# A macaron block with routed experts: routed rows padded to units of 128 in place of 256, four experts to a block

## The chip, the cores and the metric

The kernel runs on one core of one Trainium2 chip. The metric is the device time of one execution in microseconds (us), a median over runs. The engines are TensorE (PE, with its weight loads as PEld), VectorE (DVE), ScalarE (ACT), GpSimd (POOL) and SyncE (SP). Each runs its own instruction stream in order and waits for the others through semaphores. A sequencer ahead of each engine handles waits, register work and the issue of transfers; the profile does not count that as busy time of the engine.

## What is computed

8192 tokens of width 128 (32 sequences of 256) pass three residual steps: half a mixture-of-experts layer, attention, and half a mixture-of-experts layer again, each on layer-normalised input.

```python
x = x + 0.5 * ffn(layernorm(x)); x = x + attn(layernorm(x)); x = x + 0.5 * ffn(layernorm(x))
# ffn: E, K, HID = 8, 2, 512
logits = xf @ gate_w + gate_b
top_w, top_i = top_k(logits, K);  gw = softmax(top_w)
combine = (gw[:, :, None] * one_hot(top_i, E)).sum(axis=1)
for e in range(E):
    h = gelu(xf @ w1[e] + b1[e])
    out = out + combine[:, e:e + 1] * (h @ w2[e] + b2[e])
out = out + gelu(xf @ ws1 + bs1) @ ws2 + bs2          # shared expert, all tokens
```

Every token meets the shared expert and, in effect, two of eight routed ones. Attention has 16 heads; its softmax is over an 8 x 8 matrix of features of a head, not over positions, so it needs one 128 x 128 matrix per sequence.

## The kernel before

**Chunks, groups and passes.** The tokens are eight chunks of 1024. The kernel has four layers of work in its own counting: layer 0 and 1 are the first mixture for chunks 0 to 3 and 4 to 7, layer 2 and 3 the second mixture for the same. A pass (layer L, chunk s) normalises a chunk, computes its gate, ranks the tokens of each expert, and scatters every token twice (16 indirect DMAs of GpSimd, L522) into slots of DRAM, sorted by expert. Passes of layers 2 and 3 first gather and add the results of layers 0 and 1 (16 indirect DMAs, L536, then `combine_choice`, L1034) and run attention. Layers 4 and 5 in the code only gather, add and store. Scatters and gathers stand in GpSimd's queue in the order of the table `SENDS`.

**Groups and units.** Routing is closed per group of two or four chunks (`GROUPS`, six of them). In a group the rows of each expert are padded to a multiple of `UNIT` rows; `table` (L967, VectorE) builds at run time which expert and which row each unit has. The number of units is fixed in advance as the most that can occur, `RT = (2 t - 8) // UNIT + 8` for t tokens: 23 for 2048 tokens and 39 for 4096 at `UNIT` 256. `NB`, the blocks of a group, is that over `UNITS` (units in a block), rounded up: 12, 12, 20, 20, 12, 12, in sum 88.

**Blocks.** A block is 512 rows. It is a shared one (`"S"`, all rows by the shared expert; 32 of them) or a routed one (`"R"`, `UNITS` units with an expert each). The list `ORDER` sets their order: four shared, R0, four shared, R1, R2, eight shared, eight shared, R3, R4, R5, eight shared; 120 blocks.

**What a block is made of.** SyncE loads it five steps ahead into one of four slots (`load_block`, L371): one transposing DMA for a shared block (L380), one per unit for a routed block (L389), each after a look-up of its row (`look_up`, L328). PE does `up` (L636): for each of four hidden chunks and each unit three matmuls (bf16 high and low parts), whose columns are the unit's rows. ScalarE applies Gelu per hidden chunk and unit (L778), VectorE splits the result into high and low parts (L1094, two halves), PE does `down` (L652): a bias matmul per unit and, for four hidden chunks and four tiles of 128 rows, three matmuls. A routed result is copied (L787) and stored to DRAM (L396); a shared one is added to x by VectorE.

The expert of a unit is known at run time only. PE and ScalarE read it into a register with a table load (L329), one per unit, and address the weights with it:

```python
def expert_of(n):
    return [look_up(pe, etab, unit_of(n, h), SH) for h in range(UNITS)]      # routed blocks
# up, for each hidden chunk j, unit h with expert e:
pe.matmul(bank[:, own], at_expert(w1h, e, cols), xT[:, slot, 0, own], ...)   # L647
pe.matmul(bank[:, own], at_expert(w1h, e, cols), xT[:, slot, 1, own], ...)   # L648
pe.matmul(bank[:, own], at_expert(w1l, e, cols), xT[:, slot, 0, own], ...)   # L649
# down, for each j and tile t with e = es[t // tiles]:
pe.matmul(bank[:, t, :], gh, at_expert(w2h, e, cols), ...)                   # L671, L672 with w2l, L673 with gl
```

**Order.** Step n of the main loop holds, on PE, `up(n+2)`, passes' parts of half-step 2n, `down(n+1)`, parts of half-step 2n+1. The other engines follow the same steps. Which part of which pass stands at which half-step is the table `START` (one start per layer and chunk) plus the offsets in `PLANS`. All of it is written out by hand; no scheduler moves anything.

Of the kernel before, what the change touches and what calls it, by code (L numbers as in the profile page):

```python
# [24 lines left out]
CHUNK = TILES * P  # L25
BT = 4
BLOCK = BT * P
UT = 2
UNIT = UT * P
UNITS = BT // UT  # L30
RING = 4
# [11 lines left out]
         ("R", 5), ("S", 3, 0, 8))  # L43


START = ((-14, -9, -2, 4), (10, 18, 26, 34), (42, 55, 74, 87), (114, 127, 140, 153), (184, 192, 200, 206), (214, 220, 232, 238))

FIRST_FFN = dict(stats1=-4, norm1=0, turn1=1, split=1, low=1, gate=1, route=2, gate_tanh=2, rank=3, take_ranks=3, slots=4, weights=4,
                 count=5, table=6, share=2)
# [19 lines left out]
def macaron_block(nc, x, wq, wk, wv, wo, gate_w, gate_b, w1, b1, w2, b2, ws1, bs1, ws2, bs2, out):  # L69
# [33 lines left out]
    TOTAL = len(BLOCKS)  # L103
    FIRST_STEP = min(min(START[0]) + PLANS[0]["stats1"], -2 * AHEAD) // 2
    LAST_STEP = max(TOTAL, (max(START[5]) + LAST["store"]) // 2 + 1)

    with ExitStack() as ctx:
        def sb(name, shape, dt=F32):
            return ctx.enter_context(nc.sbuf_tensor(name, shape, dt))
# [39 lines left out]
        nidx = sb("nidx", [1, RTM])  # L149
        zero = sb("zero", [P, UT, 2 * P], BF16)  # L150

# [132 lines left out]
        def due(h):  # L284

            found = []
            for L in range(len(PLANS)):
                for s in range(PER_GROUP):
                    names = [name for name, at in PLANS[L].items() if START[L][s] + at == h]
                    if names:  # L290
# [37 lines left out]
        def look_up(eng, table, n, most):  # L328
            return nc.values_load(table[0:1, bass.ds(n, 1)], engines=[eng.engine], min_val=0, max_val=most,  # L329
                                  skip_runtime_bounds_check_because="the table is built from counts that bound its values")  # L330
# [21 lines left out]
        def _(sp):  # L352
# [46 lines left out]
            def pad_slots(j):  # L399
                sp.wait_ge(table_ready, j + 1)  # L400
                for e in range(experts):
                    row = look_up(sp, padrow[:, j, :], e, XROWS - UNIT)
                    sp.dma_start(xbuf[bass.ds(row, UNIT), :].rearrange("(p j) d -> p j d", j=UT), zero[:, :, :])\
                        .then_inc(padded, 16)
# [29 lines left out]
            def parts(h):  # L434
                for L, s, at in due(h):
                    if "share" in at:
                        store_shared(L, s)
                        shared_out.add((L, s))
                        if (L, s) == (0, 0):
# [3 lines left out]
                            for j in range(len(GROUPS)):  # L443
                                row = base[j] + experts * CAP[j]
                                sp.dma_start(xbuf[row:row + UNIT, :].rearrange("(p j) d -> p j d", j=UT), zero[:, :, :])\
                                    .then_inc(zero_ready, 16)
# [728 lines left out]
```

## Time and profile before

| | |
|---|---|
| time, median of 3 runs | 1017.05 us (1016.69 to 1017.26) |
| profiled execution, its own time | 1016.49 us |
| its span | 1014.8 us |
| PE busy | 834.8 us, 82% |
| VectorE busy | 702.9 us, 69% |
| GpSimd busy | 579.7 us, 57% |
| ScalarE busy | 478.6 us, 47% |
| mean granted clock of TensorE | 0.933 |

The span runs from the first to the last instruction of the profiled execution. Busy times overlap, and matmuls are pipelined, so the length of one matmul (0.22 or 0.27 us) is longer than the distance to the next one; the distance is what PE needs for it. Register operations and table loads of a sequencer are in the trace with start and length, but in no busy time.

### The profile page before, as it was taken

Reading aid. Unit: us, or ns where it says so; the run is one execution under the profiler, and the core shown is the slowest. Engines: PE = TensorE matmul, PEld = TensorE weight load, DVE = VectorE, ACT = ScalarE, POOL = GpSimd, SP = SyncE. Lnnn points to the kernel's source line nnn. Section 1 sums busy time; section 2 is a strip of 40 time slices with the busy share of each in tenths; the row PEclk is TensorE's granted clock in tenths of the full one; section 3 lists DMA queues with packets and bytes.
Section 4 is the critical chain, followed back from the end, with each engine's and each line's share of the span. In section 5 each row is a group of like instructions: output and inputs, shape, how many; then the busy total and the mean of one; then the engine's idle time right before and its main releaser. Section 6 shows DMA issues by size and latency. Waiting matters only on the chain.

```text
span 1014.8 us, 28725 instructions
## 1 busy us (share of the span) xinstructions
PE 834.8 (82%) x9547; PEld 735.9 (73%) x9578; DVE 702.9 (69%) x2070; ACT 478.6 (47%) x1064; POOL 579.7 (57%) x543
## 2 busy tenths in 40 slices
PE   2265877988788999989999989488699988898994
PEld 2243767967688889988776769488588987897763
DVE  4795677567867877778689697487586736455565
ACT  1152445544545465555554435345355664564531
POOL 3473662477773175733577205707433378777775
PEclk9977799999989999999999999799799998998997
DMA  3863434436534446434343325224244663796632
GB/s 119 258 151 112 112 107 119 111 112 143 135 88 123 109 115 141 116 83 116 98 110 85 92 58 107 69 77 114 64 106 115 155 143 111 161 175 132 165 104 73
DMA packets 232791, 118.87 MB, mean 117 GB/s; under 512 B 141583, under 2 KB 223310, under 8 KB 232654
## 3 DMA queue, kind: packets, MB, share of 16 engines
q1 hardware_dynamic: 216270, 83.44, 33.9%
q0 software_dynamic: 16384, 33.59, 12.6%
q8 instruction: 88, 1.44, 0.6%
q14 instruction: 49, 0.40, 0.1%
HBM read 25.99 MB, written 59.51 MB: 84 GB/s over the span
## 4 chain that ended last, share of the span: by engine, by line
PE 29%; DVE 28%; POOL 17%; issue 9%; ACT 4%; DMA 3%; SPq 1%; ACTq 0%; POOLq 0%; DVEq 0%
POOL yg L536 13%; DVE gl L1094 7%; POOL slots_in L522 4%; PE yps L671 4%; PE yps L672 4%; PE yps L673 4%; DVE X L1034 3%; DVE xn L892 3%; ACT g L778 3%; PE hps L648 3%; PE hps L649 3%; PE hps L647 3%; DVE st L867 3%; PE c L615 2%; PE c L577 2%
## 5 line engine op out<-in xcount | busy, mean ns | idle before, releaser
L522 POOL DMA_INDIRECT slots_in<-xhl,idx x256 | 287.5, 1123 | 339.9 <-DVE idx L955 231.2
L778 ACT ACTIVATE g<-hps,b1t 128x256 f32<-128x256 f32 (+1 forms) x832 | 351.4, 521 | 134.5 <-PE hps L649 130.8
L671 PE MATMUL yps<-w2h,g 128*128 (+1 forms) x1920 | 345.8, 225 | 32.2 <-DVE gl L1094 32.2
L1094 DVE TENSOR_TENSOR gl<-g 128x1024 bf16<-128x1024 f32 x240 | 287.4, 1222 | 116.0 <-ACT g L778 113.4
L672 PE MATMUL yps<-w2l,g 128*128 (+1 forms) x1920 | 344.9, 225 | 0.0
L673 PE MATMUL yps<-w2h,gl 128*128 (+1 forms) x1920 | 344.9, 225 | 0.0
L536 POOL DMA_INDIRECT yg<-slots_out,gix x256 | 283.5, 1107 | 85.6 <-issue 76.8
L648 PE MATMUL hps<-xT,w1h 128*128 128x256 bf16 (+1 forms) x832 | 247.1, 297 | 2.4 <-issue 0.9
L647 PE MATMUL hps<-xT,w1h 128*128 128x256 bf16 (+1 forms) x801 | 235.0, 293 | 16.5 <-issue 16.2
L649 PE MATMUL hps<-xT,w1l 128*128 128x256 bf16 (+1 forms) x832 | 246.6, 296 | 0.0
L671 PEld LDWEIGHTS yps<-w2h,g 128*128 128x128 bf16 x1920 | 194.2, 101 | 39.3 <-issue 29.8
L672 PEld LDWEIGHTS yps<-w2l,g 128*128 128x128 bf16 x1920 | 194.2, 101 | 5.2 <-issue 0.7
L673 PEld LDWEIGHTS yps<-w2h,gl 128*128 128x128 bf16 x1920 | 194.0, 101 | 0.0
L787 ACT ACTIVATE yout<-yps 128x512 f32<-128x512 f32 x88 | 52.7, 599 | 197.2 <-PE yps L673 195.1
L1034 DVE SCALAR_TENSOR_TENSOR X<-yg,wts,X 128x128 f32<-128x128 f32 x256 | 70.2, 347 | 83.4 <-DMA yg<-slots_out,gix 83.0
L647 PEld LDWEIGHTS hps<-xT,w1h 128*128 (+1 forms) x832 | 84.2, 101 | 40.7 <-issue 21.0
L649 PEld LDWEIGHTS hps<-xT,w1l 128*128 (+1 forms) x832 | 83.4, 100 | 26.8 <-issue 4.1
L577 PE MATMUL c<-idf,xn 128*128 128x128 f32 x192 | 35.1, 334 | 82.2 <-DVE xn L892 79.2
L648 PEld LDWEIGHTS hps<-xT,w1h 128*128 (+1 forms) x832 | 83.4, 100 | 21.4 <-issue 2.8
L577 PEld LDWEIGHTS c<-idf,xn 128*128 128x128 f32 x192 | 27.2, 172 | 86.2 <-DVE xn L892 69.1
L754 ACT ACTIVATE xnT<-c 128x512 f32<-128x512 f32 x48 | 28.3, 602 | 93.3 <-PE c L577 93.1
L892 DVE TENSOR_SCALAR xn<-X,mv,rstd 128x128 f32<-128x128 f32 x192 | 53.2, 359 | 0.1
(139 smaller groups left out, 681.3 us busy)
## 6 DMA issues: line engine op xcount, KB each, us to landing
slots_out<-yout SPq DMA_DIRECT2D x88, 256.0 KB
slots_in<-xhl SPq DMA_DIRECT2D x16, 512.0 KB, 3.8
slots_in<-zero SPq DMA_DIRECT2D x54, 128.0 KB, 5.8
X<-in_L_attn_x_dram SPq DMA_DIRECT2D x8, 512.0 KB, 6.1
wst<-in_L_ffn_w_dram SPq DMA_DIRECT2D x16, 256.0 KB, 4.0
slots_in<-xhl,idx POOLq DMA_INDIRECT x256
yg<-slots_out,gix POOLq DMA_INDIRECT x256
out_dram<-X SPq DMA_DIRECT2D x32, 128.0 KB
```

The source lines that it names most:

```text
L522: pool.indirect_dma_start(xbuf[:, :], bass.IndirectOffsetOnAxis(idx[:, f % 2, a:a + 1], 0), xhl[:, f % 2, a % TILES, :], None).then_inc(sc ...
L536: pool.indirect_dma_start(yg[:, k % 2, a, :], None, ybuf[j][:, :], bass.IndirectOffsetOnAxis(gix[:, c, a:a + 1], 0))\
L647: pe.matmul(bank[:, own], at_expert(w1h, e, cols), xT[:, slot, 0, own], start=True, stop=False)
L648: pe.matmul(bank[:, own], at_expert(w1h, e, cols), xT[:, slot, 1, own], start=False, stop=False)
L649: last = pe.matmul(bank[:, own], at_expert(w1l, e, cols), xT[:, slot, 0, own], start=False, stop=True)
L671: pe.matmul(bank[:, t, :], gh, at_expert(w2h, e, cols), start=False, stop=False)
L672: pe.matmul(bank[:, t, :], gh, at_expert(w2l, e, cols), start=False, stop=False)
L673: last = pe.matmul(bank[:, t, :], gl[:, g, j, t * P:(t + 1) * P], at_expert(w2h, e, cols), start=False, stop=j == HC - 1 and t == BT - 1)
L778: last = act.activation(g32[:, n % 2, j, own], hps[j][:, own], ACT.Gelu, bias=b1t[:, bass.ds(e * HC + j, 1)])
L892: last = dve.tensor_scalar(xn[:, n % 2, t, :], tile_of(c, t), mv[:, t, 0:1], rstd[:, t:t + 1], ALU.subtract, ALU.mult)
L1034: step(dve.scalar_tensor_tensor(xc, yg[:, k % 2, ch * TILES + t, :], wts[:, ch, bass.ds(c * TILES + t, 1)], xc, ALU.mult, ALU.add))
L1094: dve.tensor_tensor(gl[:, g, j:j + 2, :], g32[:, g, j:j + 2, :], top_halves(g32[:, g, j:j + 2, :]), ALU.subtract)\
```

## The change

`UNIT` becomes 128 and `UNITS` 4: a block is still 512 rows, now four units with an expert each. `RT` becomes 39 and 71, `NB` 10, 10, 18, 18, 10, 10, in sum 76; with 32 shared blocks 108. Padding rows per expert shrink to 128, and the tables are longer. `START` puts the passes of layers 2 to 5 earlier, by 4, 4, 8, 8 half-steps in layer 2, 12 in layer 3, 14 in layer 4 and 16, 16, 22, 20 in layer 5.

```diff
-UT = 2
+UT = 1
...
-START = ((-14, -9, -2, 4), (10, 18, 26, 34), (42, 55, 74, 87), (114, 127, 140, 153), (184, 192, 200, 206), (214, 220, 232, 238))
+START = ((-14, -9, -2, 4), (10, 18, 26, 34), (38, 51, 66, 79), (102, 115, 128, 141), (170, 178, 186, 192), (198, 204, 210, 218))
```

On PE, `up` of a routed block began like this before. `L329` is the table load of the experts, `ISA` a fused register operation and `REGISTER_ALU` an ALU operation of the sequencer; from `L647 ISA` on, the piece stands eight times in a block:

```order
L329 TENSOR_LOAD etab x2
L647 ISA
L647 MATMUL hps<-xT,w1h 128x256
L648 MATMUL hps<-xT,w1h 128x256
L649 REGISTER_ALU
L649 MATMUL hps<-xT,w1l 128x256
```

Now the piece stands sixteen times, with half the columns in each matmul, and four table loads stand ahead:

```order
L329 TENSOR_LOAD etab x4
L647 ISA
L647 MATMUL hps<-xT,w1h 128x128
L648 MATMUL hps<-xT,w1h 128x128
L649 REGISTER_ALU
L649 MATMUL hps<-xT,w1l 128x128
```

In `down` on PE, before, two tiles shared the two register operations; this stands eight times in a block:

```order
L671 REGISTER_ALU
L671 MATMUL yps<-w2h,g 128x128
L672 REGISTER_ALU
L672 MATMUL yps<-w2l,g 128x128
L673 MATMUL yps<-w2h,gl 128x128
L671 MATMUL yps<-w2h,g 128x128
L672 MATMUL yps<-w2l,g 128x128
L673 MATMUL yps<-w2h,gl 128x128
```

Now every tile has its own two; this stands sixteen times in a block:

```order
L671 REGISTER_ALU
L671 MATMUL yps<-w2h,g 128x128
L672 REGISTER_ALU
L672 MATMUL yps<-w2l,g 128x128
L673 MATMUL yps<-w2h,gl 128x128
```

Per routed block PE's stream so has 68 register operations in place of 34 and four table loads in place of two. SyncE has four look-ups and transposing DMAs of 128 rows in place of two of 256, ScalarE sixteen Gelus of 128 columns in place of eight of 256, and four table loads.

## Rows read from the trace of the kernel before

**Rows 1.** The page, part 1: busy us (share of the span), instructions.

```profile
PE 834.8 (82%) x9547; PEld 735.9 (73%) x9578; DVE 702.9 (69%) x2070; ACT 478.6 (47%) x1064; POOL 579.7 (57%) x543
```

**Rows 2.** The page, part 4: the chain that ended last, by engine.

```profile
PE 29%; DVE 28%; POOL 17%; issue 9%; ACT 4%; DMA 3%; SPq 1%; ACTq 0%; POOLq 0%; DVEq 0%
```

**Rows 3.** Windows, us busy (instructions) of PE, PEld, DVE, ACT, POOL; clock; DMA.

```profile
0.00:105.00 105.00, 43.80 (x298) 30.74 (x302) 69.07 (x267) 29.94 (x52) 51.76 (x65) 0.88 0.57 158
105.00:942.50 837.50, 737.50 (x8650) 664.40 (x8668) 591.77 (x1728) 422.76 (x970) 476.75 (x435) 0.94 0.47 113
942.50:1014.80 72.30, 53.50 (x604) 40.77 (x609) 42.03 (x77) 25.93 (x43) 51.20 (x44) 0.90 0.40 108
```

**Rows 4.** Timeline of PE's matmuls: start us, length us, line, tiles.

```profile
104.64 0.39 PE L647 MATMUL hps<-xT,w1h 128*128 128x256 bf16 x1 [15.20 <-issue]
...
890.06 0.27 PE L647 MATMUL hps<-xT,w1h 128*128 128x256 bf16 x1
890.17 0.27 PE L648 MATMUL hps<-xT,w1h 128*128 128x256 bf16 x1
...
892.90 0.22 PE L671 MATMUL yps<-w2h,g 128*128 x1
892.96 0.22 PE L672 MATMUL yps<-w2l,g 128*128 x1
...
895.59 0.27 PE L647 MATMUL hps<-xT,w1h 128*128 128x256 bf16 x1
```

**Rows 5.** PE's sequencer by line: count, ns min/median/max, first and last start.

```profile
L647 PEldq FUSED_REGOPS  x8: 46/46/46, 391.1 to 392.8; - x8
L649 PEldq ALU_OP  x7: 32/32/32, 391.2 to 392.7; - x7
...
L671 PEldq ALU_OP  x8: 32/32/32, 160.5 to 162.1; - x8
```

**Rows 6.** The same, between two routed blocks: table loads and first register operation.

```profile
L329 PEldq TENSOR_LOAD <-etab x2: 302/307/312, 894.6 to 895.0; - x2
...
L647 PEldq FUSED_REGOPS  x1: 46/46/46, 895.4 to 895.4; - x1
```

**Rows 7.** Timeline of SyncE's issues in a stretch without waits.

```profile
891.27 2.84 SPq L389 DMA_TRANSPOSE xT<-slots_in  x2
894.23 0.50 SPq L396 DMA_DIRECT2D slots_out<-yout  x1
895.24 2.85 SPq L389 DMA_TRANSPOSE xT<-slots_in  x2
```

**Rows 8.** Input transposes by line, pieces of 256 and of 512 rows.

```profile
L389 SPq DMA_TRANSPOSE xT<-slots_in x176: 1186/1206/2359, 90.4 to 917.8; - x176
...
L380 SPq DMA_TRANSPOSE xT<-slots_in x32: 1225/1232/2223, 35.5 to 972.7; - x32
```

**Rows 9.** Timeline of SyncE ahead of the first routed block.

```profile
90.37 2.86 SPq L389 DMA_TRANSPOSE xT<-slots_in  x2
93.28 0.58 SPq L361 DMA_DIRECT2D wst<-in_L_ffn_w_dram  x1
```

**Rows 10.** Timeline of ScalarE, the Gelus of one routed block.

```profile
891.05 3.03 ACT L778 ACTIVATE g<-hps,b1t 128x256 f32<-128x256 f32 x8 [0.19 <-PE hps L649]
```

**Rows 11.** GpSimd's scatters and gathers by line, in three windows.

```profile
L522 POOL DMA_INDIRECT slots_in<-xhl,idx x16: 952/960/1892, 799.5 to 821.0; - x16
...
L536 POOL DMA_INDIRECT yg<-slots_out,gix x128: 940/944/3282, 822.3 to 1006.0; - x128
...
L536 POOL DMA_INDIRECT yg<-slots_out,gix x34: 940/945/3282, 958.1 to 1006.0; - x34
```

**Rows 12.** Window at the low clock, columns as in rows 3.

```profile
919.30:925.80 6.50, 5.38 (x50) 5.33 (x51) 4.40 (x4) 0.05 (x1) 5.37 (x4) 0.50 0.22 55
```

**Rows 13.** Timeline of PE in that window.

```profile
921.34 0.31 PE L671 MATMUL yps<-w2h,g 128*128 x1
921.45 0.31 PE L672 MATMUL yps<-w2l,g 128*128 x1
```

## The prediction

> **What bounds the kernel now.** I read the page's busy times first [rows 1]. TensorE (PE) works 834.8 of 1014.8 us; VectorE comes to 702.9 us over 120 steps, 5.9 us a step. The chain that ended last [rows 2] names no single owner: PE, VectorE and GpSimd take turns. So I cut the span in three [rows 3]. Up to 105 us the weights arrive. From 105 us (first routed block, 104.64 [rows 4]) to 942.5 us (`up` of the last one) PE is busy 737.5 of 837.5 us: it sets the pace, with 100 us of waits at the passes of attention and routing. The end belongs to GpSimd: from the last scatter at 799.5 us it issues 16 scatters and then 128 gathers without a pause until 1006.0 us [rows 11].
>
> Inside a PE-bound stretch a routed block takes 5.53 us, from one block's first matmul at 890.06 to the next one's at 895.59 [rows 4]. In it `up` issues 24 matmuls of 256 columns, 0.11 us apart; `down` issues 48 of 128 columns, 0.055 to 0.06 us apart. 24 x 0.11 + 2 x 0.11 (bias) + 48 x 0.056 = 5.5 us. The array has no gap.
>
> The view that matters for this change is another one: PE's sequencer, which page and timeline do not count as busy. A routed block picks its expert at run time, so the sequencer does register work between matmuls. In `up`, each pair (hidden chunk, unit) costs one fused register operation and one ALU operation: eight pairs start at 391.1 to 392.8 us, 7 steps in 1.7 us, 0.24 us a pair, 0.12 us an operation, with three matmuls and their weight loads inside each step [rows 5]. In `down`, two ALU operations stand ahead of each (hidden chunk, unit): eight pairs start at 160.5 to 162.1 us, 0.23 us a pair, 0.115 an operation, with six matmuls inside each step [rows 5]. Two table loads, the wait and the way to the next block's first register operation take 894.6 to 895.4 us, 0.8 us [rows 6]; I take 0.37 us a load and 0.1 us for the wait. So the sequencer needs 8 x 0.24 + 2 x 0.12 + 8 x 0.23 + 0.85 = 4.85 us for a block, against 5.5 us of the array. It is hidden today, by 0.65 us.
>
> The register operations show as 32 to 46 ns long, and yet start 115 to 120 ns apart [rows 5]; I price them by the distance. The Trainium skill ("Perfetto Trace Analysis", section "Sequencer-only Instruction (DRAIN, etc)") says that a profile reports of such an instruction only its execution, and neither fetch and decode ahead of it nor the push behind it. By the reported length 68 operations would cost some 2.7 us and hide; by the distance they don't. The trace agrees with the page.
>
> **The change, part by part.**
>
> *Blocks.* Routed blocks fall from 88 to 76, shared ones stay 32. At 5.5 us this removes 66 us of PE work.
>
> *Units.* Each routed block now has four units of 128 rows. Array work stays: 48 matmuls of 128 columns in `up` are 48 x 0.056 = 2.7 us, as 24 of 256 columns were; `down` keeps its 48, the bias has four. But every register operation comes per unit: 16 pairs in `up`, 4 for the bias, 16 pairs in `down`, 4 table loads. Sequencer: 16 x 0.24 + 4 x 0.12 + 16 x 0.23 + 4 x 0.37 + 0.1 = 3.84 + 0.48 + 3.68 + 1.48 + 0.1 = 9.6 us; with the unrounded operations (0.118, 0.112 us) 9.4. I take 9.5 us. Within a group the array now has 3 x 0.056 = 0.17 us of work per 0.23 us of sequencer, so it starves and the sequencer sets the block. That is 4.0 us more for each of 76 blocks.
>
> *Who else could be slower than 9.5 us?* SyncE: a piece of an input transpose takes 1.21 us to issue at 256 rows and 1.23 at 512 [rows 8], so size hardly counts. A block of two pieces and a store repeats every 3.97 us, a second piece follows the first after 1.64 us [rows 7]: four pieces make 3.97 + 2 x 1.64 = 7.25 us. ScalarE: eight Gelus of 256 columns end 3.03 us after the first [rows 10], 0.36 us apart; sixteen of 128 cost at most 16 x 0.36 = 5.8 us, plus 0.6 for the copy of the result. VectorE's 5.9 us a step includes its passes. None reaches 9.5. The wider tables of `table` and the smaller padding (64 KB in place of 128) lie off this path; I cost them at nothing, covered by PE.
>
> *Start.* SyncE issues the last two expert loads behind the first routed block's transposes (90.37, then 93.28 us) [rows 9]. Two more pieces put the weights, and the first routed block, 3.3 us later.
>
> *The moved passes.* The table `START` moves later passes 4 to 22 half-steps earlier. Their work is the same. With PE slower, the gathers (16 in 23 us) mostly finish before the steps that wait for them; the tightest I find is the third pass of layer 3, where a scatter and a gather (45 us) have three steps of some 12 us. I leave 10 us of such waits inside the next term.
>
> **The sum,** against the profiled execution (span 1014.8 us, its own time 1016.49; the runs' median is 1017.05). From the first routed block's `up` to the last one's there are 75 routed and 20 shared blocks. Of today's 737.5 us of PE work there, 107 blocks x 5.52 = 591 us are blocks; 147 us are the work of the passes and what a slow clock costs after waits. I keep the 147.
> Start of the last routed block's `up`: 105 + 3.3 + 75 x 9.5 + 20 x 5.5 + 147 = 1078 us.
> From there: `up` and `down` of the block before (8 us), a shared `up` (2.6), the last `down` (4.2), copy and store (some 5): 20 us. Only then may GpSimd gather for the last two chunks: 32 gathers, 1.45 us apart (34 from 958.1 to 1006.0) [rows 11], and 8.8 us from the last one's issue to the end of the span: 31 x 1.45 + 8.8 = 54 us. 1078 + 20 + 54 = 1152, and 1.7 us around the span: **1154 us**, 13% slower.
>
> **Rivals.**
>
> *Faster: the register work hides.* If operations of four units overlap the array as those of two do now (a price nearer the 32 to 46 ns shown), SyncE is next, with 7.25 us a routed block. Last `up`: 105 + 3.3 + 75 x 7.25 + 110 + 147 = 909 us. Then the end is GpSimd's: the last scatter starts some 17 blocks earlier, at 786 us, and needs 23 us, 8 x 23 us of gathers and 8.8 us: 1002, with 1.7 about 1003 us. It decides below some 7.7 us a routed block, where my sum comes to 1017. Against it: not one of the rows on register operations shows less than about 0.11 us between two. Chance 0.07.
>
> *A slow clock.* The granted clock is 0.50 at 919.3 to 925.8 us, after a wait of PE, and matmuls of 128 columns are 0.107 us apart there, 1.2 in place of 2.4 GHz [rows 12, 13]. An array that starves in every group might be throttled often. At that level a block has 100 x 0.107 = 10.7 us of array work, 1.2 us over the sequencer's 9.5: 75 x 1.2 = 90 us, about 1244 us if it holds all the time. The Trainium skill ("TensorE: Matmul & The Clock Gate", section "A second HAM failure mode: psum-queue depth-cycling") tells of a kernel whose short, frequent idling between groups of matmuls made its clock swing between the two levels. Here the clock fell only after waits of microseconds, so far as I looked; no row shows a starved stream. Chance 0.10.
>
> *The waits stay.* I let today's 100 us of PE waits between 105 and 942.5 us vanish, since VectorE gets 4 us more per step to be ahead. If they stay whole: 1254 us; half: 1204. Chance 0.10.
>
> **How the numbers follow.** Forecast as worked out, 1100 to 1195 us (waits and clock a little better or worse, 9.0 to 9.8 us a block): 0.70. The two slower rivals, 1195 to 1255: 0.20. Faster: 0.07. Something that lands within 0.2% of before (2 us, about what a measurement of this kernel can tell from none): 0.02; the last 0.01 is slower still. The range reaches from 1095 to 1235. Faster 0.08, same 0.02, slower 0.90.
>
> **What would show it.** In the changed kernel's trace: plain routed blocks 9.4 to 9.6 us apart; matmuls of one group 0.056 us apart, then a gap; the sequencer's pairs at 0.23 to 0.24 us without slack; PE idle between 105 us and the end well over today's, mostly in pieces under 0.1 us; SyncE, ScalarE and VectorE waiting for PE; the last gathers starting behind the last routed store instead of behind the gathers before them. Wrong would be plain blocks near 5.5 or 7.3 us (register work hidden), or near 10.7 (clock).

## The result, and the profile after

The changed kernel takes 1113.87 us (1113.16 to 1114.19, 4 runs) against 1016.93 us: a ratio of 1.097 (1.094 to 1.099), 97 us slower. Its profiled execution has a span of 1112.3 us.

The page of the changed kernel, parts 1 and 4 (busy us, then the chain that ended last), answers to [rows 1, 2]:

```profile
PE 927.2 (83%) x10635; PEld 779.7 (70%) x10666; DVE 682.4 (61%) x2046; ACT 533.9 (48%) x1564; POOL 578.1 (52%) x543
...
PE 50%; POOL 15%; issue 11%; DVE 11%; DMA 2%; ACT 2%; SPq 1%; ACTq 0%; POOLq 0%; DVEq 0%
```

With a tenth fewer blocks PE is busy 92 us longer, and the chain that was shared is now half PE's. Busy misleads here, though. The timeline of PE's matmuls in the changed kernel, inside a routed block and at its end, answers to [rows 4]:

```profile
984.52 0.23 PE L647 MATMUL hps<-xT,w1h 128*128 128x128 bf16 x1 [1.43 <-issue]
984.59 0.22 PE L648 MATMUL hps<-xT,w1h 128*128 128x128 bf16 x1
984.64 0.22 PE L649 MATMUL hps<-xT,w1l 128*128 128x128 bf16 x1
984.76 0.23 PE L647 MATMUL hps<-xT,w1h 128*128 128x128 bf16 x1
...
992.87 0.22 PE L673 MATMUL yps<-w2h,gl 128*128 x1
994.49 0.23 PE L647 MATMUL hps<-xT,w1h 128*128 128x128 bf16 x1 [1.40 <-issue]
```

The three matmuls of a unit start 0.05 to 0.07 us apart, then comes a step to the next unit, 0.24 us from the first of one to the first of the next. Because each matmul is written down as 0.22 us long, the rows overlap and the array seems busy. Between two blocks it has nothing for 1.40 us. From block to block (984.52 to 994.49) it is 9.97 us, where it was 5.53.

PE's sequencer by line in that block, answering to [rows 5, 6]:

```profile
L647 PEldq FUSED_REGOPS  x16: 46/46/46, 984.4 to 988.3; - x16
L671 PEldq ALU_OP  x16: 32/32/32, 989.0 to 992.6; - x16
L329 PEldq TENSOR_LOAD <-etab x4: 296/304/308, 992.8 to 993.9; - x4
```

By these rows and the matmuls above, `up` takes 3.9 to 4.1 us, the bias 0.5, `down` 3.7, the loads and the wait to the next first operation 1.6: one behind the other, they are the block.

The windows that answer to [rows 3] (same columns), cut at the first and the last routed `up`:

```profile
0.00:108.60 108.60, 44.80 (x298) 31.06 (x302) 70.11 (x268) 30.20 (x52) 52.04 (x66) 0.87 0.53 144
108.60:1034.70 926.10, 827.55 (x9709) 706.39 (x9728) 567.93 (x1690) 477.00 (x1462) 470.80 (x429) 0.94 0.37 92
1034.70:1112.30 77.60, 54.86 (x632) 42.26 (x638) 44.34 (x90) 26.68 (x50) 55.24 (x48) 0.85 0.40 110
```

SyncE's timeline in a plain stretch, answering to [rows 7]: four pieces take 5.97 us, but each block is 9.7 us apart, so SyncE waits.

```profile
989.52 5.97 SPq L389 DMA_TRANSPOSE xT<-slots_in  x4
995.61 0.50 SPq L396 DMA_DIRECT2D slots_out<-yout  x1
999.19 5.96 SPq L389 DMA_TRANSPOSE xT<-slots_in  x4
```

### The profile page after: what moved, and what is told of

It reads as the page before. It is cut to its first block, busy times and chain, and to the rows that moved or that the text cites. A ratio compares the mean times of both kernels' runs of the same rounds, so it can differ in the third digit from the quotient of the medians.

```text
span 1112.3 us, 34633 instructions
## 1 busy us (share of the span) xinstructions
PE 927.2 (83%) x10635; PEld 779.7 (70%) x10666; DVE 682.4 (61%) x2046; ACT 533.9 (48%) x1564; POOL 578.1 (52%) x543
## 4 chain that ended last, share of the span: by engine, by line
PE 50%; POOL 15%; issue 11%; DVE 11%; DMA 2%; ACT 2%; SPq 1%; ACTq 0%; POOLq 0%; DVEq 0%
PE hps L647 10%; PE yps L672 8%; POOL yg L536 8%; POOL slots_in L522 7%; PE hps L649 7%; PE hps L648 6%; PE yps L671 6%; PE yps L673 5%; DVE gl L1094 3%; PE yps L662 2%; PE c L615 2%; ACT g L778 2%; PE c L583 1%; DVE X L1034 1%; PE c L577 1%
## 5 line engine op out<-in xcount | busy, mean ns | idle before, releaser
L778 ACT ACTIVATE g<-hps,b1t 128x128 f32<-128x128 f32 (+1 forms) x1344 | 414.0, 417 | 230.1 <-PE hps L649 222.9
L1094 DVE TENSOR_TENSOR gl<-g 128x1024 bf16<-128x1024 f32 x216 | 261.3, 1224 | 288.8 <-ACT g L778 269.6
L647 PE MATMUL hps<-xT,w1h 128*128 128x128 bf16 (+1 forms) x1313 | 339.5, 260 | 93.1 <-issue 87.8
L648 PE MATMUL hps<-xT,w1h 128*128 128x128 bf16 (+1 forms) x1344 | 345.1, 259 | 2.1 <-issue 0.5
L649 PE MATMUL hps<-xT,w1l 128*128 128x128 bf16 (+1 forms) x1344 | 344.2, 258 | 0.0
L671 PE MATMUL yps<-w2h,g 128*128 (+1 forms) x1728 | 334.8, 221 | 8.9 <-DVE gl L1094 8.8
L647 PEld LDWEIGHTS hps<-xT,w1h 128*128 (+1 forms) x1344 | 145.1, 108 | 165.2 <-issue 109.5
L672 PEld LDWEIGHTS yps<-w2l,g 128*128 128x128 bf16 x1728 | 170.5, 99 | 21.1 <-issue 2.3
L671 PEld LDWEIGHTS yps<-w2h,g 128*128 128x128 bf16 x1728 | 170.7, 99 | 17.3 <-DVE gl L1094 6.5
L673 PEld LDWEIGHTS yps<-w2h,gl 128*128 128x128 bf16 x1728 | 169.9, 98 | 0.0
L649 PEld LDWEIGHTS hps<-xT,w1l 128*128 (+1 forms) x1344 | 146.5, 109 | 21.3 <-issue 3.3
L648 PEld LDWEIGHTS hps<-xT,w1h 128*128 (+1 forms) x1344 | 148.2, 110 | 12.9 <-issue 2.5
L1034 DVE SCALAR_TENSOR_TENSOR X<-yg,wts,X 128x128 f32<-128x128 f32 x256 | 70.1, 346 | 27.5 <-DMA yg<-slots_out,gix 27.1
L577 PE MATMUL c<-idf,xn 128*128 128x128 f32 x192 | 29.2, 292 | 34.7 <-DVE xn L892 31.9
L577 PEld LDWEIGHTS c<-idf,xn 128*128 128x128 f32 x192 | 22.3, 149 | 37.7 <-DVE xn L892 19.5
```

The costliest lines, as they stand in the source:

```text
L577: last = pe.transpose(bank[:, t, :], xn[:, n % 2, h * HALF + t, :], idf[:, :])
L649: last = pe.matmul(bank[:, own], at_expert(w1l, e, cols), xT[:, slot, 0, own], start=False, stop=True)
L671: pe.matmul(bank[:, t, :], gh, at_expert(w2h, e, cols), start=False, stop=False)
L672: pe.matmul(bank[:, t, :], gh, at_expert(w2l, e, cols), start=False, stop=False)
L673: last = pe.matmul(bank[:, t, :], gl[:, g, j, t * P:(t + 1) * P], at_expert(w2h, e, cols), start=False, stop=j == HC - 1 and t == BT - 1)
L778: last = act.activation(g32[:, n % 2, j, own], hps[j][:, own], ACT.Gelu, bias=b1t[:, bass.ds(e * HC + j, 1)])
```

## The experiments

The theory: a routed block takes what PE's sequencer needs for table loads and register operations, per unit. Its rivals: the smaller matmuls themselves, SyncE's four pieces, ScalarE's sixteen Gelus, the new `START`. Each run below changes the kernel before or the changed one in one place; x12_static_start changes x3_static. The code is cut where `...` stands.

| run | base | edit | us | ratio to before (95%) |
|---|---|---|---|---|
| x1_regs | before | PE's register work per 128 rows | 1206.5 | 1.188 (1.185 to 1.190) |
| x2_cols | before | PE's matmuls of 128 columns, register work as before | 1016.9 | 1.0015 (0.999 to 1.004) |
| x3_static | changed | no register work on PE | 1044.6 | 1.027 (1.025 to 1.030) |
| x4_loads | changed | eight table loads on PE | 1240.8 | 1.222 (1.219 to 1.224) |
| x5_sync | before | SyncE's four pieces | 1058.9 | 1.042 (1.040 to 1.045) |
| x6_scalar | before | ScalarE's sixteen Gelus | 1053.3 | 1.036 (1.032 to 1.041) |
| x7_start | changed | old `START` | 1164.7 | 1.147 (1.144 to 1.150) |
| x9_array_after | changed | 24 more matmuls, fixed addresses | 1162.0 | 1.144 (1.141 to 1.148) |
| x10_array_before | before | the same 24 | 1053.0 | 1.037 (1.034 to 1.040) |
| x12_static_start | x3_static | two passes four half-steps later | 1029.2 | 1.013 (1.009 to 1.018) |

**x1_regs and x2_cols: which half of PE's change costs.**

```diff
 def expert_of(n):
...
-    return [look_up(pe, etab, unit_of(n, h), SH) for h in range(UNITS)]
+    return [look_up(pe, etab, unit_of(n, h), SH) for h in range(UNITS) for _ in range(2)]            # x1_regs
+    return [e for h in range(UNITS) for e in 2 * [look_up(pe, etab, unit_of(n, h), SH)]]             # x2_cols
```

> The kernel before (units of 256, 88 routed blocks, old START); on TensorE alone each unit is treated as two spans of 128 columns, each with a table load and register operations of its own. SyncE, ScalarE, VectorE, GpSimd and the block count stay. Theory (PE's sequencer sets a routed block): about 10.0 us a routed block as in the changed kernel, last routed up at 105 + 87 x 10.0 + 20 x 5.5 + 66 = 1151 us, total 1220 to 1240 us. Rival SyncE (four pieces of a transpose cost the time) and rival ScalarE (sixteen Gelus): about 1017 us, since neither is touched.

> The kernel before; on TensorE alone up and the bias run in spans of 128 columns, but the two spans of a unit share their register operations and their load, so the sequencer has the 34 register operations of before. Theory: within 5 us of before, 1012 to 1022 us, routed block 5.5 us. Rival (smaller matmuls and twice the weight loads are what costs): a routed block of about 10 us and over 1200 us.

With SyncE, ScalarE, `START` and the 88 blocks as before, x1_regs takes 190 us more. It differs from x2_cols only in its table loads and register operations, so these alone brought the 190 us. ScalarE's copies of the result in x1_regs stand a block apart:

```profile
1071.27 0.60 ACT L787 ACTIVATE yout<-yps 128x512 f32<-128x512 f32 x1 [2.80 <-PE yps L673]
...
1081.24 0.60 ACT L787 ACTIVATE yout<-yps 128x512 f32<-128x512 f32 x1 [2.85 <-PE yps L673]
```

That is 9.97 us, as in the changed kernel. x2_cols, with the same matmuls and weight loads and half the register operations, is the kernel before within the interval. Its plain blocks are 5.59 us apart (929.12 to 934.71) where they were 5.52, so the smaller matmuls and their weight loads cost next to nothing here. The total of x1_regs is 14 us under its expectation: of the 66 us that I allowed for the passes only some 47 remained (1132 - 105 - 87 x 10.0 - 110, with 1132 us as the last routed `up`).

**x3_static and x4_loads: less and more of it in the changed kernel.**

```diff
 def expert_of(n):
...
-    return [look_up(pe, etab, unit_of(n, h), SH) for h in range(UNITS)]
+    return list(range(UNITS))                                # x3_static
...
-                    up(n + 2, experts_of[n + 2])
+                    up(n + 2, expert_of(n + 2))              # x4_loads: loaded once more, for up
```

> The changed kernel, but TensorE uses experts 0 to 3 for the four units of every routed block, at addresses known in advance: no table load and no register operation on TensorE. (So the expert of a unit is not the routed one in up and down.) SyncE, ScalarE and all else as in the changed kernel. Theory: the 10.0 us go; what is next is SyncE at about 7.25 us in plain routed stretches, and GpSimd at the end; 995 to 1020 us. Rivals SyncE, ScalarE or small matmuls: 1100 us or more as in the changed kernel.

> The changed kernel with each unit's expert loaded twice on TensorE, once for up and once for down: eight table loads a block in place of four, the same number of register operations (16 of them of the slightly longer fused kind). Theory: nothing hides them, so 4 x 0.36 + 16 x 0.012 = 1.6 us a block, 75 x 1.6 = 122 us: 1225 to 1240 us. If another engine sets the block: no change, 1114 us.

Four more loads, and the slightly longer kind of 16 register operations, made 127 us, 1.67 us a block, less than 1 us over the range; plain blocks are 11.62 us apart (1086.52 to 1098.14), by ScalarE's copies of the result in x4_loads:

```profile
1086.52 0.60 ACT L787 ACTIVATE yout<-yps 128x512 f32<-128x512 f32 x1 [2.24 <-PE yps L673]
...
1098.14 0.60 ACT L787 ACTIVATE yout<-yps 128x512 f32<-128x512 f32 x1 [2.70 <-PE yps L673]
```

Nothing hides a load. Without any load or register operation, x3_static is 69 us faster than the changed kernel: the theory holds. But it stayed 28 us over the kernel before, and my expectation of 995 to 1020 us missed. In plain stretches SyncE now sets the pace, 7.5 us a block, as its timeline in x3_static shows:

```profile
902.49 6.34 SPq L389 DMA_TRANSPOSE xT<-slots_in  x4
908.96 0.50 SPq L396 DMA_DIRECT2D slots_out<-yout  x1
909.98 6.45 SPq L389 DMA_TRANSPOSE xT<-slots_in  x4
```

But that pace does not set the total. From the last scatter on, GpSimd issues its gathers without a pause to the end, as in the kernel before [rows 11]; the excess is that the last scatter starts at 831.5 us and not at 799.5. The lines for scatters and gathers at the end of x3_static:

```profile
L522 POOL DMA_INDIRECT slots_in<-xhl,idx x16: 956/962/1802, 831.5 to 852.9; - x16
L536 POOL DMA_INDIRECT yg<-slots_out,gix x128: 941/947/3272, 854.2 to 1036.4; - x128
```

**x12_static_start: what else is in x3_static.** In the kernel before, the scatter of the second pass of layer 2 starts 398.8 us into the span; in x3_static 426.0. The new `START` puts the third pass two steps nearer to the second, its combine waits for a gather that ends only at 405 us, and that second pass' scatter stands behind the combine in VectorE's order. The line for scatters in x3_static (ns min/median/max, first and last start):

```profile
L522 POOL DMA_INDIRECT slots_in<-xhl,idx x4: 962/987/1628, 426.0 to 429.9; - x4
```

The same in the kernel before:

```profile
L522 POOL DMA_INDIRECT slots_in<-xhl,idx x3: 959/973/996, 398.8 to 401.4; - x3
```

So this run starts the third and the fourth pass of layer 2 four half-steps later:

```diff
-START = (..., (38, 51, 66, 79), ...)
+START = (..., (38, 51, 70, 83), ...)
```

> As x3_static (units 0 to 3 of each routed block at fixed experts on TensorE, no register work there), with the passes of layer 2 for chunks 2 and 3 four half-steps later: START of layer 2 (38, 51, 70, 83) in place of (38, 51, 66, 79). Theory for what is left in x3_static over before: GpSimd's queue, since the combine of the third pass waits for a gather that stands behind a scatter, and holds up the next scatter by 19 us; given the two steps back, 1020 to 1037 us. Rival: SyncE's 7.3 us a routed block alone sets x3_static: unchanged, 1041 to 1047 us.

The scatter starts at 406.1 us, 20 us earlier, and 15.4 us of the total came back. So part of the excess of x3_static was GpSimd's queue and not SyncE. What is left stands in the last scatter again, at 812.3 us, 12.8 us later than in the kernel before; what holds it up there was not tried. In the changed kernel itself PE is late enough to cover this wait.

**x5_sync and x6_scalar: the other two engines alone, in the kernel before.**

```diff
-row = look_up(sp, rtab, unit_of(n, h), XROWS - UNIT)
-sp.dma_start_transpose(xT[:, slot, :, h * UNIT:(h + 1) * UNIT], xbuf[bass.ds(row, UNIT), :])
+for q in range(2):                                           # x5_sync
+    row = look_up(sp, rtab, unit_of(n, h), XROWS - UNIT) + q * P
+    at = h * UNIT + q * P
+    sp.dma_start_transpose(xT[:, slot, :, at:at + P], xbuf[bass.ds(row, P), :])
...                                                          # and PE waits for twice as many pieces
-es = [look_up(act, etab, unit_of(n, h), SH) for h in range(UNITS)] ...
+es = [look_up(act, etab, unit_of(n, h), SH) for h in range(UNITS) for _ in range(2)] ...   # x6_scalar
```

> The kernel before; on SyncE alone each unit of 256 rows is loaded in two pieces of 128 rows, each with a look-up of its own: four pieces a routed block. Theory: a block of four pieces takes SyncE 7.25 us, over the 5.5 us of TensorE in plain routed stretches (R4 and R5 above all, 24 blocks x 1.75 = 42 us, part of it under GpSimd): 1025 to 1055 us. Rival SyncE (its pieces are what makes the changed kernel slow): 1100 us or more.

> The kernel before; on ScalarE alone the Gelus of a routed block are sixteen of 128 columns in place of eight of 256, with four table loads. Theory: ScalarE needs about 6 us in a routed block at most and has 5.5 to 8 us, so 1014 to 1030 us. Rival ScalarE (its small Gelus are what slows the changed kernel): over 1060 us.

x5_sync came out 4 us above its range: SyncE needs 7.5 us a block in plain stretches (912.86 to 920.39), as in x3_static. Here the time is lost behind the last scatter, in R4 and R5: the scatter is 6 us later than before (805.9 us), the last copy of a result 43 us (996.8). SyncE's timeline in x5_sync:

```profile
912.86 6.38 SPq L391 DMA_TRANSPOSE xT<-slots_in  x4
919.36 0.50 SPq L398 DMA_DIRECT2D slots_out<-yout  x1
920.39 6.24 SPq L391 DMA_TRANSPOSE xT<-slots_in  x4
```

x6_scalar missed: I expected at most 1030 us and it is 1053. Sixteen Gelus end 4.23 us after the first where eight took 3.03 [rows 10], by ScalarE's timeline in x6_scalar:

```profile
922.39 4.23 ACT L778 ACTIVATE g<-hps,b1t 128x128 f32<-128x128 f32 x16 [1.12 <-PE hps L649]
```

Plain blocks of x6_scalar stay at 5.52 us (970.36 to 975.88, ScalarE's copies), so ScalarE's rate is no bound there; the last scatter, at 799.5 us in the kernel before, comes at 827.0. I take the time to be lost in the passes, where a block's Gelus stand between PE and VectorE; shown is only that 27.5 of the 36 us are lost before the last scatter, not in which wait. Either engine alone costs some 40 us in the kernel before; in the changed one both lie under PE's 10 us.

**x7_start: is it the new `START`?**

```diff
-START = (..., (38, 51, 66, 79), (102, 115, 128, 141), (170, 178, 186, 192), (198, 204, 210, 218))
+START = (..., (42, 55, 74, 87), (114, 127, 140, 153), (184, 192, 200, 206), (214, 220, 232, 238))
```

> The changed kernel with the START of before: units of 128 and 108 blocks, but the passes of layers 2 to 5 stand as late as before. Theory: the routed block stays at 10.0 us; but the last scatter now stands at step 86.5, behind the step at which R5 is to be loaded (85), so R5 starts some 15 us late, and the 8 gathers of 23 us start 60 us later and set the end again: 1150 to 1180 us. If the new START were what costs the time: faster than the changed kernel's 1114 us.

The total came out in the range: R5's first block is 29.9 us behind the block ahead of it, waiting for the last scatter (some 20 us late, where I had 15), and the 8 gathers set the end, though not in one row: GpSimd pauses three times between them, for 17, 21 and 6 us. The new table is not what costs; without it the change would be 51 us slower still.

**x9_array_after and x10_array_before: where the array has slack.**

```diff
 # down, behind the bias of a routed block
+for k in range(24 if routed(n) else 0):
+    pe.matmul(bank[:, k % BT, :], zero[0:96, 0, 0:P], b2rep[:, k % BT, :], start=False, stop=False)
```

> The changed kernel with 24 more matmuls of 128 columns in each routed block, at fixed addresses, adding zeros to the result: 24 x 0.056 = 1.34 us more of array work, no register operation. Theory: the array has slack under the sequencer, so the block stays within 0.3 us of 10.0 and the total at 1110 to 1130 us. If the array set the block: 75 x 1.34 = 100 us more, 1214 us.

> The kernel before with the same 24 matmuls of zeros in each routed block. Theory: here the array sets plain blocks, 5.5 to 6.9 us; 88 x 1.34 = 118 us, part of it in waits at the passes and under GpSimd at the end: 1070 to 1130 us. If the sequencer or another engine set the block of before too: near 1017 us.

In the kernel before a plain block goes from 5.5 to 6.82 us (931.76 to 938.58): all of the 1.34 us shows. ScalarE's copies of the result, one block apart, in x10_array_before:

```profile
931.76 0.60 ACT L789 ACTIVATE yout<-yps 128x512 f32<-128x512 f32 x1 [3.11 <-PE yps L675]
...
938.58 0.60 ACT L789 ACTIVATE yout<-yps 128x512 f32<-128x512 f32 x1 [3.00 <-PE yps L675]
```

In the changed kernel it goes from 10.0 to 10.4 us; the same copies in x9_array_after, two blocks apart:

```profile
1029.03 0.60 ACT L789 ACTIVATE yout<-yps 128x512 f32<-128x512 f32 x1 [3.44 <-PE yps L675]
...
1049.89 0.60 ACT L789 ACTIVATE yout<-yps 128x512 f32<-128x512 f32 x1 [3.48 <-PE yps L675]
```

So the array does set the block before, and has most of 1.34 us free after. Both totals missed, in opposite ways. x9_array_after is 48 us slower, more than the 16 us I allowed: 0.4 us a plain block, about 0.017 us for each of the 24 pairs of weight load and matmul, so these are cheap but not free; and in steps with a pass the array has less room. x10_array_before is only 36 us slower for 118 us of added array work: some 80 us went into waits that the kernel before has anyway, at the passes (the last scatter, at 828.0 us, is only 28.5 us later) and under GpSimd's gathers at the end.

## Why the prediction was right in direction and off in size

**The mechanism holds.** PE's sequencer sets a routed block: x1_regs makes the kernel before slow with the register work alone, x3_static takes it out of the changed one, x2_cols clears the matmuls. The "faster" rival (the register work hides) is refuted by x1_regs and x3_static, and the price of a register operation is its distance, not its written length. One sign that I named did not show: by its busy time PE idles no more than before, 98.6 us between the first and the last routed `up` where it was 100.0 [rows 3], since each matmul is written down as 0.22 us and covers the gaps.

**The block, 9.5 us forecast: 10.0 measured.** A term too small, by 75 x 0.5 = 37 us. The distances I read (0.24 and 0.23 us a pair, 0.36 a load) are there unchanged; what I left out is that every 32nd instruction or so is late (last section).

**The 147 us of the passes: 66 measured.** This is the step that failed. From the first to the last routed `up` it is 926.1 us; 75 x 10.0 + 20 x 5.5 = 860 leave 66, and waits that are left are in them. I kept the passes' PE work as if it stood in line with the blocks. It does so in the kernel before, where the array is the bound. Once the sequencer is, matmuls at fixed addresses cost it little (in x9_array_after 0.4 us for array work of 1.34), and the array does them in the gaps it has. The windows of a plain stretch and of R2, where attention passes run, in the changed kernel:

```profile
950.00:1034.00 84.00, 70.87 (x834) 58.49 (x832) 32.88 (x65) 39.95 (x137) 45.66 (x40) 0.96 0.41 104
...
340.30:525.40 185.10, 170.65 (x2080) 149.80 (x2080) 118.53 (x377) 103.44 (x335) 77.01 (x71) 0.94 0.37 94
```

R2 takes 185.1 / 18 = 10.3 us a block with its passes, a plain stretch 10.0, and PE's idle share falls from 16% to 8%.

Among shared blocks, whose weights stand at fixed addresses, nothing fell away. ScalarE's copies of a result, from the last but one of R2 to the first of R3, in the changed kernel:

```profile
524.61 0.60 ACT L787 ACTIVATE yout<-yps 128x512 f32<-128x512 f32 x1 [2.93 <-PE yps L673]
...
666.65 0.60 ACT L787 ACTIVATE yout<-yps 128x512 f32<-128x512 f32 x1 [3.08 <-PE yps L673]
```

The same copies in the kernel before:

```profile
488.73 0.60 ACT L787 ACTIVATE yout<-yps 128x512 f32<-128x512 f32 x1 [2.11 <-PE yps L673]
...
617.69 0.60 ACT L787 ACTIVATE yout<-yps 128x512 f32<-128x512 f32 x1 [2.60 <-PE yps L673]
```

These two routed and sixteen shared blocks take 142.0 us, 34 more than 2 x 10.0 + 16 x 5.5, and took 129.0, 30 more than 18 x 5.5. So half of the 66 us stands there, and what fell away fell away among routed blocks.

**The start, 3.3 us later: 3.6.** The windows are cut at 108.6 us, where I had 105 (the first routed matmul starts at 108.44 us, before at 104.64).

**The end, 74 us behind the last `up`: 77.6**, but partly for another reason. GpSimd's timeline at the end of the changed kernel:

```profile
1025.77 0.94 POOL L536 DMA_INDIRECT yg<-slots_out,gix  x1 [0.30 <-issue]
1035.25 0.94 POOL L536 DMA_INDIRECT yg<-slots_out,gix  x1 [8.54 <-issue]
```

And the line for gathers of the result from there to the end (ns min/median/max, first and last start):

```profile
L536 POOL DMA_INDIRECT yg<-slots_out,gix x48: 940/944/3279, 1035.3 to 1103.9; - x48
```

The last 48 gathers, not 32, ran in one row; the first of them started at 1035.25 us, right behind a combine on VectorE that ended at 1034.1 and freed one of the two buffers. The last result was issued for storing at 1049.4 us, so it was in time for the last 32 from 1056.9 us. `START` held the end there. R5's store would have held it some 4 us less, by an estimate: in x10_array_before these gathers start at 997.2 us, 3.7 us behind the last copy of a result, which stands at 1048.7 us here.

Together: 1152 + 37 (blocks) - 81 (passes) + 0.3 (start) + 3.6 (end) = 1112 us, the span measured. It closes because the 66 us are a remainder. That the forecast of 1154 us came within 4% of the 1114 measured is in part luck: the two large misses, 37 and 81 us, have opposite signs.

**The other rivals.** The clock did not fall in the starved stream as a rule: 0.94 in the middle, as before. But it did fall without a wait like the 4.9 us that PE had in the kernel before when it fell at 919 us [rows 12]. From 844 to 929 us, where PE never idles for over 1.7 us, the granted clock goes to its lower level (1.2 GHz) and back almost once a block, while from 929 us on the same kind of block, with idle stretches just as long, keeps the full clock. Windows of the changed kernel, at the lower level, at the upper one, and of the stretch behind:

```profile
864.50:867.80 3.30, 3.30 (x33) 3.29 (x32) 0.08 (x1) 2.28 (x8) 0.00 (x0) 0.50 0.18 40
867.90:874.60 6.70, 5.22 (x81) 4.56 (x77) 3.80 (x11) 2.69 (x9) 0.95 (x1) 1.00 0.33 82
929.30:1014.00 84.70, 71.38 (x847) 56.86 (x845) 29.22 (x49) 40.23 (x140) 51.51 (x47) 1.00 0.41 103
```

Little is lost: routed blocks stay at 10.0 to 10.5 us there, since the sequencer leaves the array time. It is the swing that the Trainium skill tells of ("TensorE: Matmul & The Clock Gate", section "A second HAM failure mode: psum-queue depth-cycling"), with the cost that the page tells of all but absent here.

Most waits of before did not stay: PE's largest, for VectorE's normalised rows at L577, falls from 79 to 32 us in total, and VectorE, ScalarE and SyncE wait for PE now. The tightest wait on a gather that I named, in the third pass of layer 3, was covered only in part: VectorE waits 7.8 us for it between 695 and 710 us, and the routed block behind takes 13.7 us.

**What the removed blocks are worth.** I took 66 us off for 12 blocks. x3_static and x12_static_start, which have the 12 blocks fewer and no register work, are still 28 and 12 us slower than the kernel before, since their last scatter comes later. Argued, and not shown, is why: SyncE and ScalarE pay per unit too, and the waits on GpSimd that the removed blocks had covered come out. My 1003 us for the "faster" rival was too hopeful as well: it has the last scatter at 786 us, and it stands at 831.5 and 812.3.

## What to carry to other kernels

Count what an engine's sequencer does per tile apart from what its array does: work addressed through registers cost here by the number of addresses, not by the size of the operands, and stays out of the busy times. Halving a tile doubles this on every engine that looks the tile up; compare both sums before the padding saved is counted as gain. And where the bound moves from one unit to another, work that was in line with the old bound may hide beneath the new one: add it up again.

## What the runs showed of the hardware that I had not expected

In the plain stretch from 954 to 1034 us of the changed kernel I compared the distances of PE's register operations and loads with their usual ones (0.112, 0.124, 0.36 us). 68 of them were late by 0.02 to 0.17 us, and counting every instruction of PE's stream (register operations, loads, weight loads, matmuls) from one late one to the next gives, in order:

```
32 32 32 30 30 32 32 32 29 32 32 32 28 32 32 32 32 61 32 32 28 32 32 32 28 33 32 32 32 28 32 32 32 61 ...
```

Further on the counts are less even, from 26 to 41. The 68 delays sum to 4.6 us over 8 blocks, 0.58 us a block, which is what parts 10.0 us from the 9.4 of the plain distances. What causes it was not tried. A weight load and its matmul at fixed addresses added about 0.017 us together to a block that the sequencer sets (x9_array_after). An ALU operation took 0.112 us to the next one, whether one or two matmuls stand between them (`down` of the changed kernel) or five (`down` of the kernel before at 160.5 to 162.1 us [rows 5]).
